# An order written by hand is changed: layer-norm powers, routing of a late chunk, the second layer's third chunk, and the last row's sums, in a two-layer attention and mixture-of-experts kernel

## The chip, the cores and the metric

One core of one Trainium2 chip. The metric is the device time of one execution in microseconds (us), the median of several runs of the same program.

## The reference, cut to what matters

Two layers over `x` of 32 sequences x 128 tokens x 128 features, with a context of 120 tokens per sequence. Each layer is a cross attention with 16 heads of width 8, gated by a tanh, and a mixture of 8 experts with 2 chosen for each token, gated as well.

```python
x = x + tanh(g_xattn[0]) * xattn0(layernorm(x), ctx, group_prob, mask, ...)
x = x + tanh(g_ffn[0])   * ffn0(layernorm(x), ...)    # routed: capacity per expert, tokens scattered to slots
x = x + tanh(g_xattn[1]) * xattn1(layernorm(x), ctx, mask, ...)
x = x + tanh(g_ffn[1])   * ffn1(layernorm(x), ...)    # every expert for every token, weighted by comb

# ffn0: pos = rank of the token among those of its expert; kept if pos < cap
dest = where(pos < cap, expert * cap + pos, dropped)
y = gelu(expert_in @ W1 + b1) @ W2 + b2 ; out = sum over 2 of gate * y[dest]
# ffn1: for e in experts: out += (a * sigmoid(b)) @ Wo ... * comb[e]
# layernorm: (x - mean) / sqrt(var + 1e-5)
```

## The kernel before, in words

**Tiles.** A row is one sequence (i from 0 to 31), a chunk is 4 rows (c from 0 to 7). `x` stays in SBUF throughout. Each of the five engines has its own program; semaphores alone tie them together, and every engine works through its program in order.

**Slots.** Attention of a layer is a loop over slots s (`attention`, SLOTS_MAIN = 136 of them). Slot s takes the scores of row s // 4, four heads at a time, into PSUM (PE, L557 and L560), the maxima (DVE, L1041), the exponentials (ACT, L856); three slots later the exponentials are turned (PE L569) and taken to SBUF (DVE L1051 or L1053, in layer 1 every fourth by ACT L864); later the weighted sums (PE L582), the inverse of the denominators, and their product (`scale`, L1071). Scores run for 128 slots, then the pipeline drains. After SLOTS_MAIN come the slots up to SLOTS_ALL, which hold only the tail of the last chunks, and in layer 1 the first units of the last stage.

All other work of a chunk hangs on slots. `behind(l, s)` of each engine compares the slot with tables. For the chunk P that is prepared for attention the offset is o = s - start_slot(l, P), in layer 1 zero for chunks 1 to 3 and 26 for chunk 4, and the table is HALF1, NEAR1, MID1, FAR1 or FAR2 (chunks 1, 1, 2, 3, 4). Its entries are: `stat` (mean and variance on DVE), `power` (`powers` on POOL: variance to the power -1/2 and a Newton step), `norm` (on DVE for chunks 1 to 3 of layer 1, there with its own Newton step `roots`; else on POOL), `turn` (PE) and `turned` (ACT), `q_project` (PE), `q_take` and `q_part0` (ACT), `q_left0`, `q_part1`, `q_left1` (POOL, or DVE for chunk 1), which split the queries in three bf16 parts, `q_out` (SP writes the parts to DRAM, three times) and `q_fetch` (SP reads them back in operand order). `k_fetch` is the same for keys, whose parts of layer 1 are made in layer 0's tail (`take_keys`, `split_keys`, SPLIT_KEYS_AT) and written by `keys_out`.

For the chunk j whose attention is done the offset is o = s - after_slot(j), with after_slot(j) = 16 j + 27, and the table is POST for j < 5 and TIGHT0 for chunks 5 to 7 of layer 0. Its entries are `stat`, `power`, `norm`, `turn`, `turned`, `gate` and `logits` (gate logits), `top` and `one_hot`, `exp`, `ranks` and `take_ranks` (the rank by a triangular matmul), `positions`, `slots` (addresses) and `send`: from there, one in each slot, 8 indirect DMAs on POOL (L1568) that scatter the chunk's rows to the experts' buffer in DRAM. In layer 0 chunks 6 and 7 have norm and slots on DVE, all others on POOL.

**Experts of layer 0** (`experts0`) are 24 jobs on PE. They begin when every send has landed (`e_fetch`). SP loads the weights of expert 0, of 1 and 2, and of 3 to 7 (`load_experts`), with `keys_out` of three sets of keys before the last of these. Results go to DRAM; `bring(i, j)` on POOL (L1587) gathers two rows per token back, through a ring of 8 (RING_Y), and `add_y(i)` on DVE (L1156, L1158) adds them to `x`. Rows 0 to 5 are done inside `experts0`; rows 6 and 7 are gathered before layer 1's attention and the others inside it, at `bring_slot(i)` and the slot behind it; they are added at `add_y_slot(i)`.

**The last stage** goes over 128 units (row i, pair p of experts, `expert1(w)`). PE makes 6 matmuls (L739 to L741), ACT the sigmoid (L988), DVE gate times value times weight into `ga` or `acc` (L1422), POOL adds `ga` to `acc` (L1657) and, after the fourth pair, folds its two halves into `total` (L1661); PE turns `total` (L747) and multiplies by Wo (L755), and DVE adds the row to `x` (L1404), which SP stores.

Of the kernel before, what the change touches and what calls it, by code (L numbers as in the profile page):

```python
# [11 lines left out]
HID1 = 256  # L12
# [119 lines left out]
def start_slot(l, P):  # L132
# [17 lines left out]
HALF1 = dict(turn=2, turned=3, q_project=5, q_take=6, q_part0=6, q_left0=7, q_part1=7, q_left1=8, q_out=(6, 7, 8), q_fetch=9)  # L150
NEAR1 = dict(NEAR, stat=6, power=6, norm=9, turn=11, turned=12, bias=20,
             q_project=14, q_take=15, q_part0=15, q_left0=15, q_part1=16, q_left1=16, q_out=(15, 16, 17), q_fetch=18)
MID1 = dict(k_project=6, k_take=7, k_part0=8, k_left0=9, k_part1=9, k_left1=10, k_out=(10, 12, 14), k_fetch=24,
            stat=15, power=15, norm=17, turn=18, turned=19, bias=30,
            q_project=21, q_take=22, q_part0=23, q_left0=23, q_part1=24, q_left1=24, q_out=(24, 25, 26), q_fetch=28)
FAR1 = dict(k_project=23, k_take=24, k_part0=25, k_left0=26, k_part1=26, k_left1=27, k_out=(28, 30, 32), k_fetch=36,
            stat=24, power=24, norm=26, turn=29, turned=30, bias=31,
            q_project=34, q_take=35, q_part0=36, q_left0=36, q_part1=37, q_left1=37, q_out=(38, 39, 40), q_fetch=43)
# [22 lines left out]
def bring_slot(i):  # L181

    c, b = divmod(i, CB)
    return {8: 0, 9: 7, 10: 9, 11: 11}[i] if c == 2 else {3: 13, 4: 21, 5: 29, 6: 37, 7: 52}[c] + 2 * b


def add_y_slot(i):

    c, b = divmod(i, CB)
    if c < 6:  # L190
        return {6: 6, 7: 6, 8: 11, 9: 13, 10: 14, 11: 15, 12: 21, 13: 22, 14: 23, 15: 24, 16: 29, 17: 30, 18: 31, 19: 32,
                20: 38, 21: 39, 22: 40, 23: 41}[i]
    return start_slot(1, c) - 8 + 2 * b

# [2 lines left out]
POST = dict(stat=0, power=1, norm=4, turn=12, turned=13, gate=16, logits=17, top=17, one_hot=18, exp=19,  # L197
            ranks=22, take_ranks=23, positions=23, slots=25, send=26, weigh=23, add_bo=26)

TIGHT0 = dict(stat=0, power=1, norm=4, turn=6, turned=7, gate=10, logits=13, top=13, one_hot=13, exp=14,  # L200
              ranks=15, take_ranks=17, positions=17, slots=17, send=18)
TIGHT = dict(stat=0, power=1, norm=4, turn=7, turned=8, gate=11, logits=12, top=12, one_hot=13, exp=14,
             ranks=16, take_ranks=17, positions=17, slots=18, send=19, weigh=17, add_bo=20)

# [3 lines left out]


def post_at(l, j):  # L210
    return POST if j < 5 else TIGHT0 if l == 0 else TIGHT6 if j == NCH - 2 else TIGHT

# [3 lines left out]
KEYS = NCH - 2  # L216
KEYS_AT = (3, 20)

SPLIT_KEYS_AT = {5: (0, 1), 8: (2,), 19: (3, 4, 5)}

ON_DVE = NCH - 2

# [24 lines left out]
def flamingo(nc, t, out, scratch):  # L247
# [761 lines left out]
    def vector_program(dve):  # L1009
# [250 lines left out]
        def behind(l, s):  # L1260
            for i in range(EARLY_ROWS, B):
                if l == 1 and s == add_y_slot(i):
                    add_y(i)
            if l == 1 and s == 36:
                scale_bo1()
            if l == 1 and s == HALF1["q_left0"]:
                left0(0, HALVED, 1)
            if l == 1 and s == HALF1["q_part1"]:
                part1(0, HALVED, 1)
            if l == 1 and s == HALF1["q_left1"]:  # L1270
                left1(0, HALVED, 1)
            for P in range(1, NCH):
                o, C, at = s - start_slot(l, P), l * NCH + P, prep_at(l, P)
                if not looped(l, P):
                    continue
                if o == at["stat"]:
                    stat_rows(0, C, l, P)
                if l == 1 and P in ON_DVE1:
                    if o == at["norm"]:
                        roots(0, C)  # L1280
                        normalise_rows(0, C, P)
                    if P == 1 and o == at["q_left0"]:
                        left0(0, C)
# [122 lines left out]
        def expert1(w):  # L1406
            i, c, b, p = of_unit(w)
            if b == 1 and p == 0 and c + 1 < NCH:
                low_rows(c + 1)
            if w < UNITS:  # L1410
                on.wait_ge(f_sig, w + 1)
                on.wait_ge(rt, step_count(NCH + c, 15))
                if p == 0:
                    dst = acc[:, i % R_ACC, :]
                    on.wait_ge(f_total, i - R_ACC + 1)
                else:
                    m = (PAIRS_E - 1) * i + p - 1
                    dst = ga[:, m % R_GA, :]
                    on.wait_ge(f_sum, m - R_GA + 1)
                for k in range(2):  # L1420
                    half = slice(k * HID1, (k + 1) * HID1)
                    dve.scalar_tensor_tensor(dst[:, half], ps[:, 2 * (w % R_UP) + k, 0:HID1], comb[:, c, b, 2 * p + k:2 * p + k + 1],  # L1422
                                             sg[:, w % R_SG, half], ALU.mult, ALU.mult).then_inc(f_gated, 1)
            i_down = row_behind(w, 2, 1)
            if i_down is not None:
                take_out(i_down)

# [35 lines left out]
    def gpsimd_program(pool):  # L1463
# [5 lines left out]
        def powers(who, n, h=0):  # L1469
# [8 lines left out]
            pool.tensor_tensor(r_s[:, 0, :], r_s[:, 4, :], half_c[:, 0:p], ALU.pow).then_inc(power, 1)  # L1478
            if newton_on_dve(who, n):
                return  # L1480
            y, t_, r, m_r = (r_s[:, j, :] for j in range(4))
# [4 lines left out]
            on.wait_ge(rstd, 6 * m + 2)  # L1486
            pool.tensor_scalar(t_, t_, -0.5, 1.5, ALU.mult, ALU.add).then_inc(rstd, 1)
            on.wait_ge(rstd, 6 * m + 3)
            pool.tensor_tensor(r, t_, y, ALU.mult).then_inc(rstd, 1)
            on.wait_ge(rstd, 6 * m + 4)  # L1490
            pool.tensor_scalar(t_, m_v[:, :, 0], -1.0, None, ALU.mult).then_inc(rstd, 1)
            on.wait_ge(rstd, 6 * m + 5)
            pool.tensor_tensor(m_r, t_, r, ALU.mult).then_inc(rstd, 1)

        def normalise_rows(who, n, c):
            slot, r_s = ln_slot(who, n), rs[:, who]
            on.wait_ge(ln_rstd[who], 6 * (n + 1))
            if who == 0:
                on.wait_ge(ln_T[0], n)
            elif n < NCH:  # L1500
                on.wait_ge(scatter[n % 2], 128 * (n // 2))
            else:
                on.wait_ge(scatter[n % 2], 128 * (NCH // 2))
                on.wait_ge(ln_T[1], n - 1)
            for b in range(CB):
                pool.tensor_scalar(xn[:, slot, b, :], x[:, c * CB + b, :], r_s[:, 2, b:b + 1], r_s[:, 3, b:b + 1], ALU.mult, ALU.add).then_inc(ln_norm[who], 1)

        def spread_v(l, i):
            U, (c, b) = l * B + i, divmod(i, CB)
# [80 lines left out]
        def behind(l, s):  # L1590
# [27 lines left out]
                    bring(i, s - bring_slot(i))  # L1618
            if l == 1 and (s - LAST_AT) % LAST_EVERY == 4 and 0 <= (s - LAST_AT) // LAST_EVERY < E:
                less_last((s - LAST_AT) // LAST_EVERY)  # L1620
            if l == 0 and s == 124:
                one_mask()
            if l == 0 and s % 16 == 2 and s // 16 + 1 < NCH:
                masks(s // 16 + 1)
            for j in range(NCH):
                o = s - after_slot(j)
                if o == post_at(l, j)["power"]:
                    powers(1, l * NCH + j)
                if o == post_at(l, j)["norm"] and (l == 1 or j < ON_DVE):
                    normalise_rows(1, l * NCH + j, j)  # L1630
                if l == 0 and j < ON_DVE and o == post_at(l, j)["slots"]:
# [17 lines left out]
        def expert1(w):  # L1649
            i, c, b, p = of_unit(w)  # L1650
            if w >= UNITS:
                return
            if p > 0:
                m = (PAIRS_E - 1) * i + p - 1
# [38 lines left out]
    def sync_program(sp):  # L1693
# [110 lines left out]
        def behind(l, s):  # L1804
# [30 lines left out]
            if l == 0 and s == 120:  # L1835
# [3 lines left out]
            if l == 1 and s == 24:  # L1839
# [181 lines left out]
```

## Time and profile before

| | |
|---|---|
| median of 3 runs | 927.73 us (926.29 to 928.19) |
| profiled execution, its own time | 927.35 us |
| its span | 925.6 us |
| mean granted TensorE clock | 0.952 of full speed |
| busy: PE, PE weight loads, DVE, ACT, POOL | 786.1, 619.9, 688.8, 608.2, 546.5 us |
| layer 0's attention and the tail of its routing | up to about 302 us |
| experts of layer 0 | 302 to 435 us |
| layer 1's attention | 435.7 to about 700 us |
| the last stage | about 700 us to the end |

PE is TensorE's matmuls, PEld its weight loads, DVE VectorE, ACT ScalarE, POOL GpSimd, SP SyncE. Times in rows are us from the start of the span. A queue with a q behind its name is the engine's sequencer, where DMAs are issued.

### The profile page before, as it was taken

The numbers are of one execution on the slowest core, as the hardware profiler recorded it, in microseconds if no ns is written. First come the engines' busy times: TensorE is split into PE (matmuls) and PEld (weight loads), VectorE is DVE, ScalarE is ACT, GpSimd is POOL, SyncE is SP. The second block draws the span as 40 slices with busy tenths as digits, with TensorE's granted clock in tenths as the row PEclk, the third lists the DMA queues.
The fourth block names the chain that finished last, engine by engine and source line by source line (L and its number), as shares of the span: only waits on it lengthen the run. The fifth ranks groups of instructions, "written<-read, shape, count | busy, mean of one in ns | idle before, by whom it ended". The sixth has DMA issues, their size and how long they took to land.

```text
span 925.6 us, 20429 instructions
## 1 busy us (share of the span) xinstructions
PE 786.1 (85%) x6554; PEld 619.9 (67%) x6554; DVE 688.8 (74%) x1980; ACT 608.2 (66%) x2582; POOL 546.5 (59%) x798
## 2 busy tenths in 40 slices
PE   2698998899973799998877789888978889999996
PEld 1466676676642799987555557656756768888885
DVE  5698899999987334454989799999897666666664
ACT  2498899889853445434976779799987444444442
POOL 6266578888677002030668887465324867777775
PEclk9899999999997799999988879999999999999998
DMA  6999975576248433225328365644100000000000
GB/s 163 241 267 239 268 230 154 126 172 149 61 98 311 124 112 94 73 75 127 80 66 160 102 128 132 148 112 135 46 14 23 24 23 24 24 23 13 12 1 23
DMA packets 85139, 101.68 MB, mean 110 GB/s; under 512 B 8448, under 2 KB 70853, under 8 KB 84360
## 3 DMA queue, kind: packets, MB, share of 16 engines
q1 hardware_dynamic: 80936, 92.13, 38.8%
q0 software_dynamic: 4096, 8.25, 3.6%
q8 instruction: 52, 0.85, 0.4%
q14 instruction: 55, 0.45, 0.2%
HBM read 63.32 MB, written 45.99 MB: 118 GB/s over the span
## 4 chain that ended last, share of the span: by engine, by line
PE 41%; DVE 25%; ACT 14%; issue 10%; POOL 8%; DMA 1%; SPq 0%; POOLq 0%; DVEq 0%; ACTq 0%
ACT exp L856 11%; PE psum L699 7%; PE psum L739 6%; PE psum L741 6%; PE psum L740 5%; DVE shift L1041 5%; DVE exp_T L1051 2%; PE psum L687 2%; DVE ln_stats L1023 2%; PE psum L582 2%; DVE exp_T L1053 2%; PE psum L569 2%; PE psum L688 2%; PE psum L689 2%; POOL scratch_xe L1568 2%
## 5 line engine op out<-in xcount | busy, mean ns | idle before, releaser
L856 ACT ACTIVATE exp<-psum,shift 128x120 f32<-128x120 f32 x1024 | 365.7, 433 | 72.9 <-DVE shift L1041 72.3
L856 ACT ACTIVATION_READ_ACCUMULATOR exp<-psum,shift 128x1 f32 x1024 | 272.0, 279 | 0.0
L569 PE MATMUL psum<-ident,exp 128*120 128x128 f32 x1024 | 163.8, 284 | 33.3 <-DVE exp_T L1053 19.1
L1041 DVE TENSOR_REDUCE shift<-psum 128x4 f32<-128x480 f32 x256 | 165.1, 646 | 28.0 <-PE psum L560 26.5
L1422 DVE SCALAR_TENSOR_TENSOR q_operand<-psum,comb,q_operand 128x256 f32<-128x256 f32 x256 | 111.5, 478 | 73.8 <-ACT q_operand L988 73.8
L1657 POOL TENSOR_TENSOR q_operand<-q_operand 128x512 f32<-128x512 f32 x96 | 126.5, 1318 | 58.6 <-DVE q_operand L1422 53.3
L569 PEld LDWEIGHTS psum<-ident,exp 128*120 128x120 f32 x1024 | 118.8, 142 | 52.9 <-DVE exp_T L1053 24.9
L988 ACT ACTIVATE q_operand<-psum 128x512 f32<-128x512 f32 x128 | 76.2, 599 | 114.9 <-PE psum L741 114.8
L1587 POOL DMA_INDIRECT got_rows<-scratch_y,slot_get x64 | 67.1, 1048 | 123.0 <-DMA scratch_y<-y_rows 106.6
L557 PE MATMUL psum<-neg_rows,const_bf 128*128 128x480 bf16 x256 | 98.4, 384 | 37.0 <-ACT exp L856 30.3
L560 PE MATMUL psum<-k_operand,q_operand 128*128 128x240 bf16 x512 | 97.9, 274 | 0.0
L1051 DVE TENSOR_TENSOR exp_T<-psum,group_T 120x512 f32<-120x512 f32 x128 | 85.1, 665 | 0.3 <-PE psum L569 0.2
L1568 POOL DMA_INDIRECT scratch_xe<-xn_rows,slot_put x64 | 65.8, 1029 | 19.5 <-issue 16.9
L560 PEld LDWEIGHTS psum<-k_operand,q_operand 128*128 128x128 bf16 x512 | 51.6, 101 | 35.9 <-issue 8.6
L582 PE MATMUL psum<-exp_T,v_spread 120*32 120x128 f32 x2048 | 73.6, 287 | 0.7 <-POOL v_spread L1514 0.7
L557 PEld LDWEIGHTS psum<-neg_rows,const_bf 128*128 128x128 bf16 x256 | 26.5, 103 | 68.7 <-ACT exp L856 54.3
L699 PE MATMUL psum<-w,q_operand 128*128 128x128 f32 (+1 forms) x576 | 69.1, 275 | 0.0
L699 PEld LDWEIGHTS psum<-w,q_operand 128*128 128x128 f32 (+1 forms) x576 | 66.9, 184 | 1.6 <-issue 0.7
L739 PE MATMUL psum<-w_T_split_soon,xn_T_high 128*128 128x512 f32 x160 | 67.0, 418 | 0.7 <-DVE q_operand L1422 0.7
L1053 DVE COPY exp_T<-psum 120x512 f32<-120x512 f32 x96 | 65.1, 679 | 0.9 <-PE psum L569 0.9
L582 PEld LDWEIGHTS psum<-exp_T,v_spread 120*32 120x32 f32 x2048 | 55.2, 114 | 12.9 <-issue 11.1
L741 PE MATMUL psum<-w_T_split_soon,xn_T_low 128*128 128x512 f32 x160 | 63.4, 396 | 0.0
(175 smaller groups left out, 1667.5 us busy)
## 6 DMA issues: line engine op xcount, KB each, us to landing
k_operand<-scratch_k SPq DMA_DIRECT2D x32, 360.0 KB, 6.5
q_operand<-scratch_q SPq DMA_DIRECT2D x30, 384.0 KB, 6.1
scratch_q<-parts SPq DMA_DIRECT2D x15, 384.0 KB
scratch_k<-parts SPq DMA_DIRECT2D x14, 360.0 KB, 4.7
scratch_xe<-in_zero_rows SPq DMA_DIRECT2D x8, 512.0 KB, 8.2
scratch_y<-in_zero_rows SPq DMA_DIRECT2D x8, 512.0 KB, 6.6
scratch_q<-parts SPq DMA_DIRECT2D x15, 256.0 KB
scratch_k<-parts SPq DMA_DIRECT2D x14, 240.0 KB, 4.5
```

The source lines that it names most:

```text
L557: pe.matmul(bank, ident_b, atts[l].neg[:, k, bb:bb + 1, :].broadcast_to([S, 4, S2]), start=True, stop=False)
L560: ins = pe.matmul(bank[:, 2 * u:2 * u + 2, :], qop[:, C % RING, pt, b * S:(b + 1) * S], kop[:, C % RING, pt, :, b * S2:(b + 1) * S2], star ...
L569: ins = pe.transpose(ps[0:S2, T_BANKS[G % 2], u * S:(u + 1) * S], atts[l].expS[:, G % RING_E, u, :], ident[:, :])
L582: ins = pe.matmul(sums[rows], vx[:, k2, h * 32:(h + 1) * 32], atts[l].expT[:, k2, h, :], start=(g == 0), stop=(g == 3), skip_group_check=True)
L699: ins = pe.matmul(bank[0:r_, s_ * D:(s_ + 1) * D], hT[:, n % 2, q, s_ * 128:s_ * 128 + r_], w2[:, e_, q, :], start=(q == 0), stop=(q == NC ...
L739: pe.matmul(bank, xh[:, c % 2, rows], vh, start=True, stop=False)
L741: pe.matmul(bank, xl[:, c % 2, rows], vh, start=False, stop=True).then_inc(f_up, 1)
L856: ins = act.activation(atts[l].expS[:, G % RING_E, u, :], ps[:, S_BANKS[G % 3], u * S2:(u + 1) * S2], ACT.Exp, bias=atts[l].shift[:, i % 2 ...
L1041: dve.tensor_reduce(atts[l].shift[:, i % 2, 4 * r:4 * r + 4], ps[:, S_BANKS[G % 3], 0:4 * S2].rearrange("p (h k) -> p h k", h=4), AX_X, AL ...
L1051: dve.tensor_tensor(dst, src, att0.gT[:, c % 2, b:b + 1, :].broadcast_to([S2, 4, S]), ALU.mult).then_inc(taken_v, 1)
L1422: dve.scalar_tensor_tensor(dst[:, half], ps[:, 2 * (w % R_UP) + k, 0:HID1], comb[:, c, b, 2 * p + k:2 * p + k + 1], sg[:, w % R_SG, half], ...
L1657: pool.tensor_tensor(acc[:, i % R_ACC, :], acc[:, i % R_ACC, :], ga[:, m % R_GA, :], ALU.add).then_inc(f_sum, 1)
```

## The change

Seven edits; no matmul or exponential changes.

1. `post_at`, TIGHT0 and the new table NEXT0: in layer 0 `power` stands at offset 0 for chunks 5 to 7 (1 before). Chunk 6 has its own table with turn 5, gate 8, logits and top 10, ranks 11, slots 13, send 17 (6, 10, 13, 15, 17, 18 before). On POOL the loop over `powers` now stands ahead of the loop with norm, slots and sends, for both layers.
2. SPLIT_KEYS_AT: key set 2 is split with sets 3 to 5, behind chunk 7's slots, and not ahead of chunk 7's logits.
3. `one_mask` at slot 116 (124), its load at slot 110 (120).
4. Layer 1, chunk 2: k_fetch at slot 1 (24), stat and power 12 (15), norm 14 (17), q_part0 22 (23). Rows 9 to 11 are brought at slots 2, 4, 7 (7, 9, 11), chunk 3's from 11 (13), chunk 4's from 20 (21); rows 8 to 11 are added at 7, 8, 9, 11 (11, 13, 14, 15).
5. `vbo` and `vo` are loaded at slot 31 (24), `scale_bo1` stands at 37 (36).
6. POOL's `powers` ends two small instructions sooner (no product of mean and rstd); `normalise_rows` on POOL subtracts the mean and multiplies.
7. The last unit's addition and the fold of row 31 are on DVE; POOL leaves that unit out.

```diff
-MID1 = dict(k_project=6, ..., k_out=(10, 12, 14), k_fetch=24,
-            stat=15, power=15, norm=17, turn=18, turned=19, bias=30,
-            q_project=21, q_take=22, q_part0=23, q_left0=23, q_part1=24, ...)
+MID1 = dict(k_project=6, ..., k_out=(10, 12, 14), k_fetch=1,
+            stat=12, power=12, norm=14, turn=18, turned=19, bias=30,
+            q_project=21, q_take=22, q_part0=22, q_left0=23, q_part1=24, ...)
 def bring_slot(i):
-    return {8: 0, 9: 7, 10: 9, 11: 11}[i] if c == 2 else {3: 13, 4: 21, 5: 29, 6: 37, 7: 52}[c] + 2 * b
+    return {8: 0, 9: 2, 10: 4, 11: 7}[i] if c == 2 else {3: 11, 4: 20, 5: 29, 6: 37, 7: 52}[c] + 2 * b
 def add_y_slot(i):
-        return {6: 6, 7: 6, 8: 11, 9: 13, 10: 14, 11: 15, 12: 21, ...
+        return {6: 6, 7: 6, 8: 7, 9: 8, 10: 9, 11: 11, 12: 21, ...
-TIGHT0 = dict(stat=0, power=1, norm=4, turn=6, turned=7, gate=10, logits=13, top=13, one_hot=13, exp=14,
+TIGHT0 = dict(stat=0, power=0, norm=4, turn=6, turned=7, gate=10, logits=13, top=13, one_hot=13, exp=14,
               ranks=15, take_ranks=17, positions=17, slots=17, send=18)
+NEXT0 = dict(stat=0, power=0, norm=4, turn=5, turned=6, gate=8, logits=10, top=10, one_hot=10, exp=11,
+             ranks=11, take_ranks=13, positions=13, slots=13, send=17)
 def post_at(l, j):
-    return POST if j < 5 else TIGHT0 if l == 0 else TIGHT6 if j == NCH - 2 else TIGHT
+    return POST if j < 5 else (NEXT0 if j == NCH - 2 else TIGHT0) if l == 0 else TIGHT6 if j == NCH - 2 else TIGHT
-SPLIT_KEYS_AT = {5: (0, 1), 8: (2,), 19: (3, 4, 5)}
+SPLIT_KEYS_AT = {5: (0, 1), 19: (2, 3, 4, 5)}
@@ vector_program, expert1
+            if w == UNITS - 1:
+                m = (PAIRS_E - 1) * i + p - 1
+                on.wait_ge(f_gated, 2 * w + 2)
+                on.wait_ge(f_sum, m)
+                dve.tensor_tensor(acc[:, i % R_ACC, :], acc[:, i % R_ACC, :], ga[:, m % R_GA, :], ALU.add).then_inc(f_sum, 1)
+                on.wait_ge(f_sum, m + 1)
+                on.wait_ge(f_turn, i - 1)
+                dve.tensor_tensor(total[:, i % 2, :], acc[:, i % R_ACC, 0:HID1], acc[:, i % R_ACC, HID1:2 * HID1], ALU.add).then_inc(f_total, 1)
@@ gpsimd_program, powers and normalise_rows
-            pool.tensor_tensor(r, t_, y, ALU.mult).then_inc(rstd, 1)
-            on.wait_ge(rstd, 6 * m + 4)
-            pool.tensor_scalar(t_, m_v[:, :, 0], -1.0, None, ALU.mult).then_inc(rstd, 1)
-            on.wait_ge(rstd, 6 * m + 5)
-            pool.tensor_tensor(m_r, t_, r, ALU.mult).then_inc(rstd, 1)
+            pool.tensor_tensor(r, t_, y, ALU.mult).then_inc(rstd, 3)
-                pool.tensor_scalar(xn[:, slot, b, :], ..., r_s[:, 2, b:b + 1], r_s[:, 3, b:b + 1], ALU.mult, ALU.add)...
+                pool.tensor_scalar(xn[:, slot, b, :], ..., mv[:, who, b, 0:1], r_s[:, 2, b:b + 1], ALU.subtract, ALU.mult)...
@@ gpsimd_program, behind
-            if l == 0 and s == 124:
+            if l == 0 and s == 116:
                 one_mask()
+            for j in range(NCH):
+                if s - after_slot(j) == post_at(l, j)["power"]:
+                    powers(1, l * NCH + j)
             for j in range(NCH):
                 o = s - after_slot(j)
-                if o == post_at(l, j)["power"]:
-                    powers(1, l * NCH + j)
                 ...
@@ gpsimd_program, expert1
+            if w == UNITS - 1:
+                return
@@ sync_program, behind: mask1 at slot 110 (120), vbo and vo at slot 31 (24)
```

## Rows read from the trace of the kernel before

**Rows 1.** A stretch of layer 1's start: length, busy (instructions) by engine, clock, DMA.

```profile
core 0: us, PE busy (x) PEld busy (x) DVE busy (x) ACT busy (x) POOL busy (x), PEclk, DMA share, GB/s
501.70:517.50 15.80, 10.34 (x117) 7.23 (x116) 10.61 (x26) 10.92 (x54) 13.37 (x25) 0.96 0.28 55
```

**Rows 2.** Timeline of PE, layer 1: start, duration, line, operation, [idle before <- releaser].

```profile
470.44 1.09 PE L503 MATMUL psum<-ident,xn_rows 128*128 128x128 f32 x4 [3.12 <-DVE xn_rows L1184]
...
479.72 0.37 PE L557 MATMUL psum<-neg_rows,const_bf 128*128 128x480 bf16 x1
...
515.86 0.84 PE L503 MATMUL psum<-ident,xn_rows 128*128 128x128 f32 x4 [3.49 <-POOL xn_rows L1506]
```

**Rows 3.** Timeline of DVE, maxima of layer 1's slots 19, 22, 32 and 38.

```profile
472.36 0.66 DVE L1041 TENSOR_REDUCE shift<-psum 128x4 f32<-128x480 f32 x1 [1.08 <-PE psum L560]
...
478.64 0.66 DVE L1041 TENSOR_REDUCE shift<-psum 128x4 f32<-128x480 f32 x1 [1.01 <-PE psum L560]
...
501.68 0.66 DVE L1041 TENSOR_REDUCE shift<-psum 128x4 f32<-128x480 f32 x1 [1.02 <-PE psum L560]
...
517.54 0.66 DVE L1041 TENSOR_REDUCE shift<-psum 128x4 f32<-128x480 f32 x1 [5.09 <-PE psum L560]
```

**Rows 4.** Timeline of POOL, layer 1's start.

```profile
444.72 1.01 POOL L1587 DMA_INDIRECT got_rows<-scratch_y,slot_get  x1 [0.30 <-issue]
...
446.81 0.23 POOL L1476 TENSOR_SCALAR ln_rstd<-ln_mean_var 128x4 f32<-128x4 f32 x1 [0.75 <-DVE ln_mean_var L1027]
...
483.03 1.15 POOL L1519 TENSOR_TENSOR full<-full,parts 128x512 f32<-128x512 f32 x1 [4.49 <-ACT parts L828]
...
498.48 0.24 POOL L1491 TENSOR_SCALAR ln_rstd<-ln_mean_var 128x4 f32<-128x4 f32 x1
...
507.83 0.24 POOL L1476 TENSOR_SCALAR ln_rstd<-ln_mean_var 128x4 f32<-128x4 f32 x1
...
513.97 1.74 POOL L1506 TENSOR_SCALAR xn_rows<-x_rows,ln_rstd 128x128 f32<-128x128 f32 x4
```

**Rows 5.** Timeline of SP's DMA issues, layer 1's start.

```profile
470.00 0.84 SPq L1755 DMA_DIRECT2D q_operand<-scratch_q  x2
...
483.41 2.08 SPq L1767 DMA_DIRECT2D k_operand<-scratch_k  x2
...
494.20 0.83 SPq L1755 DMA_DIRECT2D q_operand<-scratch_q  x2
```

**Rows 6.** Timeline of POOL, the tail of layer 0's routing.

```profile
258.87 0.53 POOL L1545 TENSOR_SCALAR neg_rows<-mask_in 128x120 bf16<-128x120 uint8 x1
...
275.41 0.24 POOL L1476 TENSOR_SCALAR ln_rstd<-ln_mean_var 128x4 f32<-128x4 f32 x1 [0.38 <-DVE ln_mean_var L1027]
...
277.74 1.09 POOL L1568 DMA_INDIRECT scratch_xe<-xn_rows,slot_put  x1 [0.96 <-DVE slot_weight L1201]
...
290.28 0.97 POOL L1568 DMA_INDIRECT scratch_xe<-xn_rows,slot_put  x1 [1.68 <-DVE slot_weight L1201]
```

**Rows 7.** The chain that ended last, same tail: start, duration, what.

```profile
274.06 4.68 DMA scratch_xe<-xn_rows,slot_put
...
300.06 2.17 DMA scratch_xe<-xn_rows,slot_put
```

**Rows 8.** Timeline of DVE, same tail.

```profile
264.58 0.16 DVE L1167 TENSOR_TENSOR ln_rstd<-ln_rstd 128x4 f32<-128x4 f32 x1 [0.33 <-POOL ln_rstd L1478]
...
281.58 0.65 DVE L1238 TENSOR_TENSOR got_rows<-got_rows 128x480 f32<-128x480 f32 x1
...
284.99 0.18 DVE L1083 COPY r_logits<-psum 128x32 f32<-128x32 f32 x1
```

**Rows 9.** The chain that ended last, last row.

```profile
917.29 1.25 POOL q_operand L1657
...
919.40 0.70 PE psum L747 x2
```

**Rows 10.** Timeline of DVE, two additions of the sizes of the last row.

```profile
448.12 0.42 DVE L1210 TENSOR_TENSOR full<-full,parts 128x256 f32<-128x256 f32 x1 [0.26 <-ACT parts L828]
...
675.44 0.69 DVE L1399 TENSOR_TENSOR xn_T_low<-xn_T,xn_T_high 128x512 fp32r<-128x512 f32 x1 [1.24 <-ACT xn_T_high L978]
```

More of the change, by code:

```diff
@@ L152 @@
              q_project=14, q_take=15, q_part0=15, q_left0=15, q_part1=16, q_left1=16, q_out=(15, 16, 17), q_fetch=18)
-MID1 = dict(k_project=6, k_take=7, k_part0=8, k_left0=9, k_part1=9, k_left1=10, k_out=(10, 12, 14), k_fetch=24,
-            stat=15, power=15, norm=17, turn=18, turned=19, bias=30,
-            q_project=21, q_take=22, q_part0=23, q_left0=23, q_part1=24, q_left1=24, q_out=(24, 25, 26), q_fetch=28)
+MID1 = dict(k_project=6, k_take=7, k_part0=8, k_left0=9, k_part1=9, k_left1=10, k_out=(10, 12, 14), k_fetch=1,
+            stat=12, power=12, norm=14, turn=18, turned=19, bias=30,
+            q_project=21, q_take=22, q_part0=22, q_left0=23, q_part1=24, q_left1=24, q_out=(24, 25, 26), q_fetch=28)
 FAR1 = dict(k_project=23, k_take=24, k_part0=25, k_left0=26, k_part1=26, k_left1=27, k_out=(28, 30, 32), k_fetch=36,
@@ L190, in add_y_slot @@
     if c < 6:
-        return {6: 6, 7: 6, 8: 11, 9: 13, 10: 14, 11: 15, 12: 21, 13: 22, 14: 23, 15: 24, 16: 29, 17: 30, 18: 31, 19: 32,
+        return {6: 6, 7: 6, 8: 7, 9: 8, 10: 9, 11: 11, 12: 21, 13: 22, 14: 23, 15: 24, 16: 29, 17: 30, 18: 31, 19: 32,
                 20: 38, 21: 39, 22: 40, 23: 41}[i]
@@ L1263, in behind @@
                     add_y(i)
-            if l == 1 and s == 36:
+            if l == 1 and s == 37:
                 scale_bo1()
@@ L1480, in powers @@
                 return
-            y, t_, r, m_r = (r_s[:, j, :] for j in range(4))
+            y, t_, r = (r_s[:, j, :] for j in range(3))
             on.wait_ge(power, 2 * m + 2)
@@ L1505, in normalise_rows @@
             for b in range(CB):
-                pool.tensor_scalar(xn[:, slot, b, :], x[:, c * CB + b, :], r_s[:, 2, b:b + 1], r_s[:, 3, b:b + 1], ALU.mult, ALU.add).then_inc(ln_norm[who], 1)
+                pool.tensor_scalar(xn[:, slot, b, :], x[:, c * CB + b, :], mv[:, who, b, 0:1], r_s[:, 2, b:b + 1], ALU.subtract, ALU.mult).then_inc(ln_norm[who], 1)
         def spread_v(l, i):
@@ L1620, in behind @@
                 less_last((s - LAST_AT) // LAST_EVERY)
-            if l == 0 and s == 124:
-                one_mask()
             if l == 0 and s % 16 == 2 and s // 16 + 1 < NCH:
                 masks(s // 16 + 1)
+            if l == 0 and s == 116:
+                one_mask()
+            for j in range(NCH):
+                if s - after_slot(j) == post_at(l, j)["power"]:
+                    powers(1, l * NCH + j)
             for j in range(NCH):
                 o = s - after_slot(j)
-                if o == post_at(l, j)["power"]:
-                    powers(1, l * NCH + j)
                 if o == post_at(l, j)["norm"] and (l == 1 or j < ON_DVE):
@@ L1834, in behind @@
                     load_group(s // 16 + 1)
-            if l == 0 and s == 120:
+            if l == 0 and s == 110:
                 sp.dma_start(mask1[:], t["mask1"]).then_inc(mask_in, 16)
@@ L1838, in behind @@
                 clear_spares(0, SPOILT)
-            if l == 1 and s == 24:
+            if l == 1 and s == 31:
                 sp.dma_start(vbo[:], t["f1_bo"].partition_broadcast(S)).then_inc(ld_bo1, 16)
```

## The prediction, made before the kernel was run

> **What bounds the kernel now.** I read the page first (busy shares, clock by slice), then the chain that ended last, in three places: the end of layer 0's attention, the first 40 slots of layer 1's attention, and the last row. There the timelines of PE, DVE, POOL and SP say what each wait is for. No engine bounds the whole. Layer 0's attention runs at the pace of ACT's exponentials and DVE; its routing ends on POOL's sends; the experts of layer 0 and the last stage are PE's; layer 1's attention is DVE's and ACT's. The exception is layer 1's beginning. Between 501.70 and 517.50 us DVE was busy for 10.61 of 15.80 us [rows 1], and that hole is one wait: slot 38's maxima stood 5.09 us for PE [rows 3], which stood 3.49 us for POOL's normalised rows of chunk 4 [rows 2], which came at 513.97 because POOL had worked from 483.03 on without waiting for another engine [rows 4]. Three smaller DVE waits lie ahead of it: 1.08 us at slot 19, after PE had stood 3.12 us for chunk 2's rows, 1.01 us at slot 22, in PE's slow stretch after that, and 1.02 us at slot 32, whose scores wait for chunk 2's queries, fetched at 494.20 [rows 2, 3, 5].
>
> **Layer 1, chunk 2 sooner.** No work is added on DVE: add_y of rows 8 to 11 stands at slots 7, 8, 9, 11 for 11, 13, 14, 15, chunk 2's statistics at 12 for 15, its normalising at 14 for 17. PE still turns the chunk at slot 18, and now the rows are there. What it costs: POOL takes four more gathers (rows 9 and 10) ahead of chunk 1's powers, 1.31 us each (1.01 and an issue gap of 0.30), so these powers start about 4.5 us after 446.81, near 451.3, and end near 452.6 [rows 4]. DVE wanted them at 451.5 and now has two more additions in front, which wait for their own gathers. I put the new wait at 0.9 us (bounds 0 and 2.5). DVE is nearly full up to slot 18, so chunk 2's part is cheap only there: DVE's gain by slot 22 is 1.08 + 1.01 + about 0.6 of small gaps in PE's slow stretch, less 0.9: 1.8 us.
>
> Chunk 2's first part on ACT moves one slot forward (22 for 23). Slots 19 to 32 take 501.68 - 472.36 = 29.32 us for 13, 2.26 each [rows 3]; the slots around 22 are shorter and I take 1.7. So POOL's left0, which had waited 4.49 us for it, starts 1.8 + 1.7 = 3.5 us sooner, near 479.5 [rows 4]. From there to chunk 4's normalising POOL needed 513.97 - 483.03 = 30.94 us. Taken out: one gather, since chunk 4's gathers start at slot 20 for 21 and a third one falls into the wait (1.31), and in two powers (chunk 0's second norm, chunk 4's) the two last small steps, 0.57 a pair [rows 4]. That leaves 28.5 us, so POOL could be there at 508.0. But chunk 4's powers, at 507.83 before, need DVE's statistics of slot 32, which ended at about 506.3, 1.5 us ahead of them. With DVE 1.8 us sooner, 2.8 us if slot 32's wait also goes, they start at 503.5 to 504.5, and chunk 4's normalising comes at 509.1 to 510.1: 3.9 to 4.9 us sooner. I take 4.6, because the queries' chain is helped at two more places: the k fetch (2.08 us of SP's queue) and the two loads of the last stage no longer stand in SP's queue between the parts of these queries [rows 5]. The k fetch goes to slot 1, beside the gathers for rows 6 and 7; DVE takes these at slot 6, and what it may wait there is inside the 2.5 above. Bounds of the term: 1.5 us if DVE gains nothing (only the slack at chunk 4's statistics is used), and 5.09 + 1.02 + 1.08 + 1.01 = 8.2 us if all four waits vanish. Behind slot 38 DVE waits little, so a gain there stays.
>
> **Layer 0's routing.** POOL had done one_mask at 258.87, 0.80 us with its gaps, between sends; at slot 116 it lies under a wait for chunk 4's positions. Against that, chunk 6's powers now stand ahead of two sends and of chunk 5's slots, and DVE's statistics for them end at 258.4, when POOL has been there since 257.2. POOL so loses 1.2 and wins 0.8; chunk 5's sends start 0.3 us later. Chunk 6 is normalised only 0.33 us sooner, since DVE had waited no longer for its powers [rows 8]. Its turn on PE at slot 128 for 129 stands ahead of row 31's turns, and its logits, top two and one-hot on DVE (2.0 us) ahead of row 31's scale. Followed through the slots, chunk 7's rows are added 1.3 us later. POOL's powers of chunk 7, still ahead of chunk 6's sends, start at 276.7 for 275.41, and these sends at 278.3 for 277.74 [rows 6], though chunk 6's slots are ready at 274.4. Chunk 7's normalising had waited for a scatter until 278.84 and hardly moves [rows 7].
>
> Then the gain: one set of keys of three no longer stands ahead of chunk 7's logits. A set takes 1.70 us (281.58 to 283.28), so the logits come at 283.3 for 284.99 [rows 8] and the slots 1.65 us sooner. The first send of chunk 7 stood 1.68 us for them at 290.28 [rows 6]; now chunk 6's sends end at 289.2 and it starts at 289.5. That is -0.8 us on the sends. On the other side the third set, and behind it SP's load of experts 3 to 7 (2.5 MB), comes 4 us later, so the loads run until 299 to 301 and meet the last sends. The last send took 2.17 us to land, and chunk 5's last, in the middle of loads, 4.68 us [rows 7]. I take a loss of 0.4 of these 2.51 us: net -0.4 us, bounds -0.8 and +1.7.
>
> The Trainium skill, DMA: Bandwidth & Descriptors, section Latency and other measured facts, gives HBM access as 0.2 us on average and 2 us at high load, and the 2.51 us between the two landings agree in size. By it the last send would be late by almost the full difference if loads are still running, which is the fourth rival below.
>
> **Small powers and chunk 7 of layer 1.** Each norm that POOL finishes loses two steps, 0.57 us. Most lie beside other work. In layer 1's last norm they are on the chain (716.6 to 724, POOL's sums behind them); 0.5 us, bounds 0 and 0.6.
>
> **Last row.** Before, POOL added the last unit from 917.29 (1.25 us) and folded it, and PE turned at 919.40 [rows 9]. DVE is idle then. It can start when POOL's addition of the unit ahead ends, about 917.2; a 128x512 addition takes 0.69 us and a 128x256 one 0.42 [rows 10], with 0.1 us of semaphores: PE at 918.4. That is 0.95 us, with nothing behind to hide it (bounds 0.6 and 1.2). The fold needs the turn of row 30, which is long done.
>
> **Sum** against the profiled execution's own 927.35 us (span 925.6 and 1.75 around it): 927.35 - 4.6 - 0.4 - 0.5 - 0.95 = 920.9. It was 0.38 under the median of the three runs, 927.73, so I forecast 921.3 us. A change under 0.2%, 1.9 us, could not be told from none.
>
> **Rivals.**
> 1. *Forecast* (0.54): the four terms, 918.5 to 923.5.
> 2. *DVE was the bound at layer 1's start* (0.17). It was nearly full from 479 to 501, and the same work in another order gains nothing; only the slack of 1.5 us ahead of chunk 4 is used. For: DVE's idle time up to slot 18 is small. Against: four waits that name PE. 921.3 + 3.1 = 924.4 us.
> 3. *A hidden transfer* (0.03): q and k of chunk 2 had been in time and slot 32's wait stays; 1 us less: 922.3.
> 4. *The late load of experts* (0.06) delays the last send by the whole 2.51 us: 921.3 + 2.1 = 923.4 us.
> 5. *Slower* (0.10): the second half of chunk 1's queries comes too late. POOL's gathers delay its powers by 4.5 us; DVE, ACT and SP pass that on through slots 9 to 16. Before, the fetch was issued at 470.0 and landed about 476.1, 3.6 us ahead of slot 24's scores at 479.72 [rows 2, 5]. If the k fetch and the gathers add their 2.5 us, it lands at 483.1, slot 24 is 3.4 us late and the gain behind it is gone: 927.7 - 1.85 + 3.4 = 929.3 us. It decides from a lateness of 7 us on; I see 1.3 us, as DVE catches up where the additions left.
> 6. *No net change* (0.10): new waits at slots 6 to 9 eat layer 1's gain, 4.6 us, and little else moves: 926 to 929 us, mostly within 1.9 us of the median (0.08), else above it (0.02).
>
> Faster: 0.54 + 0.17 + 0.03 + 0.06 = 0.80; the same 0.08; slower 0.10 + 0.02 = 0.12. Range: 917.7 with all four waits of DVE gone (8.2 for 4.6), and 917.0 with the small terms at their better bounds too; upward to 927.0, which takes in rivals 2 to 4 and the nearer part of 6. Outside are rival 5 and the rest of 6, some 0.17.
>
> **What would show it.** Right: PE's wait for DVE's chunk 2 rows gone; POOL's first left0 of the chunk near 479.5; chunk 4's rows near 509.5 and slot 38's maxima near 512.5; chunk 7's first send near 289.5, its last landing near 302; PE's last turn about 1 us nearer to the unit before. Wrong: DVE standing several us at slots 6 to 9 or PE at slot 24; slot 38 still waiting 5 us; experts starting later than 303.

## The result, and the profile after

The change made the kernel slower: 941.23 us median of 8 runs (938.62 to 944.33) against 927.63 us before (8 runs, 926.29 to 928.19), a ratio of 1.0151 with a 95% interval of [1.0136, 1.0166]. The forecast was 921.3 us in a range of 917.0 to 927.0. The profiled execution took 945.62 us, its span 943.8 us.

The head of the page of the kernel after. DVE, ACT and PE have the work they had (693.1, 609.3 and 787.8 us busy against 688.8, 608.2 and 786.1). POOL has 50 instructions fewer (748 for 798) and 22.1 us **more** busy time (568.6 for 546.5), although the change took two small steps out of each of its norms.

```profile
PE 787.8 (83%) x6554; PEld 621.8 (66%) x6554; DVE 693.1 (73%) x1982; ACT 609.3 (65%) x2582; POOL 568.6 (60%) x748
```

Which POOL instruction grew: the costliest groups, shapes kept apart (count | busy us, mean ns of one | idle time ahead of them), of before and then of after.

```profile
L1506 POOL TENSOR_SCALAR xn_rows<-x_rows,ln_rstd 128x128 f32<-128x128 f32 x96 | 42.3, 455 | 0.9 <-issue 0.2
```

```profile
L1513 POOL TENSOR_SCALAR xn_rows<-x_rows,ln_mean_var,ln_rstd 128x128 f32<-128x128 f32 x96 | 75.8, 800 | 5.0 <-DMA scratch_xe<-xn_rows,slot_put 4.4
```

Two things differ. One normalise takes 800 ns for 455, and there is a new wait, 4.4 us in all, for a scatter of the routing.

**Where the time went.** Starts of the same instructions in both profiled executions: the first turn of the experts of layer 0, which waits for the last send, at 318.25 us for 305.02 (+13.2); slot 8 of layer 1's attention at 466.67 for 448.79 (+17.9); slot 36 at 523.39 for 509.79 (+13.6); slot 44 at 549.90 for 534.05 (+15.9); slot 127 at 715.90 for 696.91 (+19.0); the last Wo product at 940.03 for 920.65 (+19.4). So two thirds were lost ahead of the experts, and the rest in layer 1's attention, where the gain was forecast. This execution was itself 4.4 us above the median of its kernel, and the 3.1 us between slots 44 and 127 stand in no trace of a part of the change, so they may be its own.

POOL's timeline of after, in the second half of layer 0's attention: the last two sends of chunk 2, chunk 4's normalising, chunk 3's first send, and chunk 5's normalising.

```profile
208.11 0.98 POOL L1575 DMA_INDIRECT scratch_xe<-xn_rows,slot_put  x1 [0.30 <-issue]
...
212.61 1.11 POOL L1575 DMA_INDIRECT scratch_xe<-xn_rows,slot_put  x1 [0.52 <-issue]
...
216.71 3.15 POOL L1513 TENSOR_SCALAR xn_rows<-x_rows,ln_mean_var,ln_rstd 128x128 f32<-128x128 f32 x4 [2.98 <-DMA scratch_xe<-xn_rows,slot_put]
...
226.73 1.10 POOL L1575 DMA_INDIRECT scratch_xe<-xn_rows,slot_put  x1 [0.36 <-issue]
...
244.33 3.15 POOL L1513 TENSOR_SCALAR xn_rows<-x_rows,ln_mean_var,ln_rstd 128x128 f32<-128x128 f32 x4 [1.45 <-DMA scratch_xe<-xn_rows,slot_put]
```

The chain that ended last, of after, over that stretch. It runs through POOL and through the landing of one send; before, the same stretch of the chain was DVE's maxima and copies up to 213.7 us and ACT's exponentials behind them.

```profile
209.81 1.10 POOL ln_rstd L1489
...
212.09 0.52 issue
212.61 3.92 DMA scratch_xe<-xn_rows,slot_put
...
216.71 0.81 POOL xn_rows L1513
...
217.52 2.34 POOL xn_rows L1513 x3
```

Layer 1 of after, three timelines at the places of [rows 2 to 4]: DVE (the addition at slot 6, slot 38's maxima), POOL (chunk 2's first part, chunk 4's rows), PE (its turns of chunk 2 and chunk 4).

```profile
461.99 0.45 DVE L1159 SCALAR_TENSOR_TENSOR x_rows<-got_rows,slot_weight,x_rows 128x128 f32<-128x128 f32 x1 [3.93 <-DMA got_rows<-scratch_y,slot_get]
...
533.56 0.66 DVE L1044 TENSOR_REDUCE shift<-psum 128x4 f32<-128x480 f32 x1 [7.45 <-PE psum L563]
```

```profile
498.20 1.16 POOL L1526 TENSOR_TENSOR full<-full,parts 128x512 f32<-128x512 f32 x1 [4.53 <-ACT parts L831]
...
528.34 3.15 POOL L1513 TENSOR_SCALAR xn_rows<-x_rows,ln_mean_var,ln_rstd 128x128 f32<-128x128 f32 x4
```

```profile
486.35 0.60 PE L506 MATMUL psum<-ident,xn_rows 128*128 128x128 f32 x4
...
531.63 1.09 PE L506 MATMUL psum<-ident,xn_rows 128*128 128x128 f32 x4 [5.79 <-POOL xn_rows L1513]
```

PE's wait of 3.12 us for chunk 2's rows is gone, as foreseen. But DVE stood 3.93 us at slot 6, the first part still waited 4.53 us for ACT, chunk 4's four rows take 3.15 us for 1.74, and slot 38 waits 7.45 us for 5.09.

The chain over the last row, after, which answers to [rows 9]:

```profile
936.92 0.89 DVE q_operand L1425 x2
937.81 0.02 issue
937.83 0.70 DVE q_operand L1432
938.54 0.02 issue
938.56 0.44 DVE gated_sum L1435
938.99 0.04 issue
939.04 0.45 PE psum L750 x2
```

### The profile page after: what moved, and what is told of

Read it like the earlier page. It is cut to its first block, busy times and chain, and to the rows that moved or that the text cites. A ratio compares the mean times of both kernels' runs of the same rounds, so it can differ in the third digit from the quotient of the medians.

```text
span 943.8 us, 20405 instructions
## 1 busy us (share of the span) xinstructions
PE 787.8 (83%) x6554; PEld 621.8 (66%) x6554; DVE 693.1 (73%) x1982; ACT 609.3 (65%) x2582; POOL 568.6 (60%) x748
## 4 chain that ended last, share of the span: by engine, by line
PE 39%; DVE 21%; POOL 15%; ACT 11%; issue 10%; DMA 3%; SPq 0%; POOLq 0%; DVEq 0%; ACTq 0%
ACT exp L859 8%; PE psum L702 7%; PE psum L742 5%; PE psum L744 5%; PE psum L743 5%; DVE shift L1044 4%; POOL scratch_xe L1575 4%; POOL xn_rows L1513 3%; DVE exp_T L1056 2%; PE psum L690 2%; PE psum L692 2%; PE psum L691 2%; POOL got_rows L1594 2%; DVE ln_stats L1026 2%; PE psum L585 1%
## 5 line engine op out<-in xcount | busy, mean ns | idle before, releaser
L859 ACT ACTIVATION_READ_ACCUMULATOR exp<-psum,shift 128x1 f32 x1024 | 275.7, 284 | 0.0
L1513 POOL TENSOR_SCALAR xn_rows<-x_rows,ln_mean_var,ln_rstd 128x128 f32<-128x128 f32 x96 | 75.8, 800 | 5.0 <-DMA scratch_xe<-xn_rows,slot_put 4.4
```

The lines of the kernel that those rows point to most:

```text
L859: ins = act.activation(atts[l].expS[:, G % RING_E, u, :], ps[:, S_BANKS[G % 3], u * S2:(u + 1) * S2], ACT.Exp, bias=atts[l].shift[:, i % 2 ...
L1513: pool.tensor_scalar(xn[:, slot, b, :], x[:, c * CB + b, :], mv[:, who, b, 0:1], r_s[:, 2, b:b + 1], ALU.subtract, ALU.mult).then_inc(ln_n ...
```

## The experiments

Each is compared with the kernel before on the same chip; the ratio is to that kernel, with its 95% interval.

**Edit 6 alone, and everything but edit 6.**

```diff
 only_norm: before, with edit 6          all_but_norm: after, without edit 6
```

> The kernel before with edit 6 alone (subtract, multiply in POOL's normalise_rows, two small steps fewer in powers). Theory A, after the traces of both kernels (POOL's 96 normalisings take 0.80 us each instead of 0.44): this alone costs 12 us or more of the 13.6, 939 to 942 us. Theory B (the new order of slots is what costs, the longer normalising lies mostly beside other work): within 4 us of before, 926 to 932.

> The changed kernel with edit 6 alone taken back. Theory A: faster than before, as the record's terms without the small powers say, 921 to 924 us. Theory B: still slow, 935 us or more. A middle result, 925 to 930, would say that the new order brings little or costs a little itself.

only_norm: 932.71 us, ratio 1.0076 [1.0057, 1.0095]. all_but_norm: 932.83 us, 1.0067 [1.0047, 1.0087]. Neither theory held: edit 6 costs 7 us and not 12, and the rest costs nearly as much. The loss falls into two parts of nearly equal size, which add up (1.0143 against 1.0151).

Where edit 6 costs is seen in the trace of only_norm. Eight normalise instructions of two norms, one behind the other on POOL, there and then before:

```profile
181.93 6.25 POOL L1502 TENSOR_SCALAR xn_rows<-x_rows,ln_mean_var,ln_rstd 128x128 f32<-128x128 f32 x8
```

```profile
181.63 3.47 POOL L1506 TENSOR_SCALAR xn_rows<-x_rows,ln_rstd 128x128 f32<-128x128 f32 x8
```

Before, the chain that ended last ran from 178 to 212 us through DVE, ACT and PE; in only_norm it runs through POOL alone, and slot 96 of layer 0 comes 3.15 us later. The experts' first turn stands at 308.92 us for 305.02. In layer 1 PE waits 5.12 us for chunk 4's rows (3.49 before), and slot 44 stands at 540.23 for 534.05.

**Edit 6: which operation.** One execution each, with edits in powers and normalise_rows on POOL; each keeps the number of small steps.

```diff
 sub_mult_rs                      r_s[3] = mean
+x, r_s[:, 3], r_s[:, 2], ALU.subtract, ALU.mult
 add_mult_rs                      r_s[3] = -mean
+x, r_s[:, 3], r_s[:, 2], ALU.add, ALU.mult
 mult_sub_rs                      r_s[3] = mean * rstd
+x, r_s[:, 2], r_s[:, 3], ALU.mult, ALU.subtract
```

> The kernel before, POOL's normalise_rows as subtract then multiply, but with the mean copied to the tile that held the second operand before; number and kind of the small steps as before. If the operation is what costs, one takes 0.80 us; if it is the operand's tile (stride of two elements), 0.44 us.

> The same with the negated mean: add then multiply. If the order (multiplication not first) is what costs, 0.80 us; if it is the subtraction, 0.44 us.

> The same as before but multiply then subtract (mean times rstd subtracted). If the order is what costs, 0.44 us and the time of before; if it is the subtraction, 0.80 us and some 12 us more.

Their groups of the normalise, in that order:

```profile
L1506 POOL TENSOR_SCALAR xn_rows<-x_rows,ln_rstd 128x128 f32<-128x128 f32 x96 | 75.8, 799 | 1.0 <-DMA scratch_xe<-xn_rows,slot_put 0.2 <-issue 0.2
```

```profile
L1506 POOL TENSOR_SCALAR xn_rows<-x_rows,ln_rstd 128x128 f32<-128x128 f32 x96 | 42.4, 459 | 0.8 <-issue 0.2
```

```profile
L1506 POOL TENSOR_SCALAR xn_rows<-x_rows,ln_rstd 128x128 f32<-128x128 f32 x96 | 75.9, 802 | 1.3 <-DMA scratch_xe<-xn_rows,slot_put 0.5 <-issue 0.2
```

The three executions took 934.76, 928.34 and 932.75 us. Neither the order of the two operations nor the tile that holds the mean matters: a subtraction in either place makes the instruction 0.80 us, and the same computation with the mean negated first is 0.46 us. For 96 of them that is 33.5 us of POOL's time (75.8 - 42.3), against 48 small steps taken out.

**Edits 1 to 3, 4 and 5, and 7, each alone.**

```diff
 only_route: edits 1, 2, 3       only_layer1: edits 4, 5       only_last: edit 7
```

> The kernel before with edits 1 to 3 alone (powers ahead, chunk 6's routing closer, one key set later, the mask earlier). The record says 0.4 us faster (bounds 0.8 faster, 1.7 slower), 927.2; first send of chunk 7 near 289.5, last landing near 302.

> The kernel before with edits 4 and 5 alone (layer 1's chunk 2 sooner). The record's term without the small powers' 1.14 us says 3 to 4 us faster than before, 923.5 to 925; the record's second rival says 1.5 us, 926; its slower rival says 929.

> The kernel before with edit 7 alone (last row's sums on DVE). The record says 0.95 us faster, 926.7, with PE's last turn 1 us nearer to the unit before it. The rival that this end is hidden by the store of the rows before says 0.

only_route 933.45 us, 1.0079 [1.0061, 1.0096]; only_layer1 925.42 us, 0.9991 [0.998, 1.0003]; only_last 924.78 us, 0.9977 [0.9965, 0.9989]. The second part of the loss lies in the routing's edits. Layer 1's, the largest term of the forecast, gain nothing that can be told; the last row gains 2.1 us.

**The routing taken apart.** First only chunk 5's powers, at offset 0 ahead of chunk 3's last two sends; and edits 1 to 3 with chunk 5's powers at offset 2.

```diff
 power5_alone, for chunk 5 of layer 0 only
+if s == after_slot(5): powers(1, 5)     # ahead of the loop with sends
 route_5late, edits 1 to 3 and
+dict(TIGHT0, power=2) if l == 0 and j == 5
```

> The kernel before with one move alone: in layer 0 chunk 5's powers at slot 107, ahead of chunk 3's last two sends, instead of slot 108, behind them. Theory A, from the trace with edits 1 to 3: the sends end later, the normalising on POOL must wait for the last one to land in DRAM (it reads out of the buffer that it writes), PE's turn of slot 113 stalls; 3.5 to 5 us slower than before. Theory B (what costs in edits 1 to 3 is chunk 6's closer routing in the drain): within 1 us of before.

> Edits 1 to 3 with chunk 5's powers at slot 109, so behind chunk 3's last send as before. Theory A: 4 us of the 6.7 go away, 929 us; what is left is chunk 6's closer routing, with the first send of chunk 6 later than before by 2 us. Theory B: nearly all of the 6.7 stays, 933.

power5_alone: 927.74 us, 0.9987 [0.9977, 0.9996], so my theory that this one move was the cause fell. route_5late: 931.43 us, 1.0035 [1.0022, 1.0047], between its two theories: a little under half of the loss was still there. In its trace POOL still waited 2.90 us for a send ahead of chunk 4's normalising, at 214.25, and PE 2.45 us for chunk 5's rows. I then made the three pieces of edits 1 to 3 one by one.

```diff
 powers_ahead: TIGHT0 power 0, and for all chunks of both layers on POOL
+for j: powers       # ahead of the loop with norm, slots, sends
 next0_alone: the table NEXT0 for chunk 6       keys_mask: edits 2 and 3
```

> Edit 1 without its table NEXT0: powers at offset 0 for chunks 5 to 7 of layer 0, and the loop over powers ahead of the loop with norms, slots and sends, for every chunk of both layers; everything else as before. Edits 1 to 3 together cost 6.7 us, and moving chunk 5's powers alone cost nothing. Theory A: the powers of every chunk now stand ahead of a send, so POOL's sends come 1 to 3 us later from chunk 2 on, chunk 3's last scatter lands late and the normalising of chunk 5 waits for it: 2 to 5 us slower. Rival B: the powers are not the cause, the closer table for chunk 6 is: within 1 us of before. Rival C: the late set of keys and the experts' weights behind it are the cause: within 1 us of before here.

> Only the table NEXT0 for chunk 6 of layer 0 (power 0, turn 5, gate 8, logits and top 10, ranks 11, slots 13, send 17), with the order of the loops as before. Theory B: chunk 6's turn and its logits on PE and DVE stand ahead of the last row's work, chunk 7's addition comes later and the drain is longer: 2 to 5 us slower. Rivals A (powers ahead) and C (late set of keys): within 1 us of before.

> Only edits 2 and 3: the third set of keys split behind chunk 7's slots, the one mask at slot 116 with its load at 110. Theory C: the experts' weights behind the third set load under the last sends, which land up to 2.5 us later than before, while chunk 7's first send comes up to 1.7 us sooner: 0 to 2 us slower. By A and B: 0 to 1 us faster, since the logits of chunk 7 come sooner.

powers_ahead: 933.08 us, 1.0078 [1.006, 1.0096]. next0_alone: 927.6 us, 1.0024 [1.0011, 1.0037]. keys_mask: 924.76 us, 0.9995 [0.9981, 1.0009]. The order of the powers makes nearly all of the loss. POOL in powers_ahead, chunk 4: the last small step of the powers, chunk 2's last send behind them, and the normalising.

```profile
208.33 0.20 POOL L1493 TENSOR_TENSOR ln_rstd<-ln_rstd 128x4 f32<-128x4 f32 x1
209.04 1.11 POOL L1568 DMA_INDIRECT scratch_xe<-xn_rows,slot_put  x1 [0.51 <-issue]
212.38 1.94 POOL L1506 TENSOR_SCALAR xn_rows<-x_rows,ln_rstd 128x128 f32<-128x128 f32 x4 [2.23 <-DMA scratch_xe<-xn_rows,slot_put]
```

The same work before: send, powers, normalising.

```profile
205.30 0.99 POOL L1568 DMA_INDIRECT scratch_xe<-xn_rows,slot_put  x1 [0.17 <-issue]
206.37 0.30 POOL L1476 TENSOR_SCALAR ln_rstd<-ln_mean_var 128x4 f32<-128x4 f32 x1
...
209.64 1.74 POOL L1506 TENSOR_SCALAR xn_rows<-x_rows,ln_rstd 128x128 f32<-128x128 f32 x4
```

Chunk n's normalised rows take the buffer of chunk n - 2, so `normalise_rows` waits until all of that chunk's sends have landed. Before, the last send was issued at 205.30, and the powers (206.37 to 209.6) ran while it travelled. With the powers ahead, nothing is left between send and normalising: POOL stands 2.23 us. Chunk 4 is normalised at 212.38 for 209.64, chunk 3's first send starts 2.9 us later (221.19 for 218.26), and chunk 5 pays again, on top of that debt. Its row in powers_ahead, and PE's turn of it:

```profile
239.69 1.74 POOL L1506 TENSOR_SCALAR xn_rows<-x_rows,ln_rstd 128x128 f32<-128x128 f32 x4 [1.80 <-DMA scratch_xe<-xn_rows,slot_put]
```

```profile
241.58 1.08 PE L503 MATMUL psum<-ident,xn_rows 128*128 128x128 f32 x4 [3.27 <-POOL xn_rows L1506]
```

Before, that turn stood at 238.66 without a wait for POOL. In power5_alone chunk 5's normalising waited too, 1.44 us, but came at 235.82 (235.06 before), for chunk 4's had not been delayed: PE did not wait for it and nothing was lost. That is why this one move cost nothing and the loop over all chunks 7.1 us. DVE's maxima of slot 114 in powers_ahead:

```profile
243.50 0.66 DVE L1041 TENSOR_REDUCE shift<-psum 128x4 f32<-128x480 f32 x1 [4.61 <-PE psum L560]
```

From slot 94 to slot 113 the maxima stand within 0.5 us of where they stood before; slot 114 comes 3.7 us later (before, it started at 239.77 after a wait of 0.87), slot 118 5.7 us later. The moved powers of chunks 6 and 7 stand at slots 123 and 139, so this part is not theirs. In the tail POOL then stands 2.54 us for chunk 6's statistics with two sends behind it. The first experts' turn is at 312.46 in powers_ahead (305.02 before): the loss is there in whole.

next0_alone shows a smaller one. Chunk 6's first send comes sooner (276.92 for 277.74), but its turn and logits stand ahead of row 31's work; chunk 7's powers come at 278.76 (275.41 before) and stand ahead of the second send, and the last send starts at 301.85 for 300.06. keys_mask changes nothing that can be told.

**Layer 1: the fetch of keys.** Edits 4 and 5 with k_fetch back at slot 24.

```diff
-k_out=(10, 12, 14), k_fetch=1,
+k_out=(10, 12, 14), k_fetch=24,
```

> Edits 4 and 5 with the k fetch back at slot 24. Theory A, from the trace with edits 4 and 5: DVE's wait of 3.4 us at slot 6 came from the k fetch at slot 1, beside which a gather took 6.9 us to land instead of 3.3; without it 2 to 3 us faster than with it, 922.5 to 923.5. Rival: the gathers of rows 9 and 10 ahead of the powers make the wait, then nothing changes, 925.4. Second rival: the fetch at slot 24 delays chunk 2's queries by as much, also 925.

layer1_klate: 925.8 us, 0.9977 [0.9965, 0.9988]. Two rows of the DMA issues of 434 to 445 us in only_layer1 (count, KB each, median us from issue to landing), and the DVE row of slot 6 there:

```profile
k_operand<-scratch_k SPq DMA_DIRECT2D x2, 360.0 KB, 5.5
...
got_rows<-scratch_y,slot_get POOLq DMA_INDIRECT x6, 6.9
```

```profile
447.77 0.35 DVE L1156 SCALAR_TENSOR_TENSOR x_rows<-got_rows,slot_weight,x_rows 128x128 f32<-128x128 f32 x1 [3.36 <-DMA got_rows<-scratch_y,slot_get]
```

The same view of before:

```profile
got_rows<-scratch_y,slot_get POOLq DMA_INDIRECT x6, 3.3
```

Beside the fetch the gathers took 6.9 us to land for 3.3, and DVE stood 3.36 us. With the fetch at slot 24 this wait is gone (slot 8 at 449.19; 452.33 in only_layer1). In the time this does not show: the intervals of the two kernels overlap. Slot 38's maxima waited 5.17 us in layer1_klate as before, for POOL's first part of chunk 2 still started only at 482.74, after 4.53 us for ACT; but chunk 4's rows and slot 38 both come sooner than before (513.97 and 517.54):

```profile
512.19 1.74 POOL L1506 TENSOR_SCALAR xn_rows<-x_rows,ln_rstd 128x128 f32<-128x128 f32 x4
```

```profile
516.00 0.66 DVE L1041 TENSOR_REDUCE shift<-psum 128x4 f32<-128x480 f32 x1 [5.17 <-PE psum L560]
```

**Two causes undone.** The changed kernel with the old order of the powers and the old normalising.

```diff
 two_undone: after, and
-for j: powers       # ahead of the loop
-x, mean, r_s[:, 2], ALU.subtract, ALU.mult
+x, r_s[:, 2], r_s[:, 3], ALU.mult, ALU.add
```

> The changed kernel with two things undone: POOL's powers stand where they stood before (behind the sends of their slot, chunks 5 and 7 of layer 0 at offset 1), and POOL's normalising has its old form, multiply then add, with its two small steps. All else is as changed: NEXT0 for chunk 6, keys and one mask, layer 1's chunk 2, the last row. Theory: the order of the powers and the subtraction are the two causes. What is left are parts measured alone at +2.2 us (NEXT0, 1.0024), -0.5 (keys and mask, 0.9995), -0.8 (layer 1, 0.9991) and -2.1 (last row, 0.9977): -1.2 us, so a ratio of 0.9987, within 0.996 and 1.001, where the changed kernel had 1.0151. Rival: the parts spoil each other (chunk 2's order in layer 1 after a later start, chunk 6's routing), and over 3 us of loss stay: 1.003 or more.

two_undone: 925.19 us, 0.9985 [0.9976, 0.9994], where 0.9987 was expected. Taking these two out takes the whole loss away, and no loss is seen from the parts left being together.

**A version that beats both.** Edits 4, 5 and 7, k_fetch at slot 14, and POOL's normalising as add and multiply with the negated mean, which takes one small step out. No edits 1 to 3.

```diff
+k_fetch=14
+pool.tensor_scalar(m_r, m_v[:, :, 0], -1.0, None, ALU.mult).then_inc(rstd, 2)
+x, r_s[:, 3], r_s[:, 2], ALU.add, ALU.mult
```

> The kernel before with edits 4 and 5 but the k fetch at slot 14, with edit 7, and with POOL's normalising as add then multiply, which needs one small step instead of two. From the single runs: 2 for the last row, 3 to 4 for layer 1, 0 to 1 for the small steps: 920 to 922 us, faster than both kernels.

combined: 924.23 us, 0.996 [0.9947, 0.9973]. That is 3.7 us faster, where 5 to 7 were expected. In its trace slots 0 and 44 of layer 1 both stand 1.7 us ahead of before, so edits 4 and 5 had gained nothing up to there; the distance from row 30's Wo product to the last one is 2.9 us, as in only_last.

## Why the prediction was wrong, step by step

**Small powers: the step that failed first.** The prediction counted what edit 6 removes, two steps or 0.57 us in each norm, and wrote "0.5 us, bounds 0 and 0.6". The four normalise instructions changed in the same edit, and the sum has no term for them; it went on with 1.74 us for four, as [rows 4] have it. They take 3.15 us. No row of before showed POOL subtracting a value per row, so the cost was unknown and wanted bounds on both sides. Measured: 1.0076, about 7 us slower, not 0.5 faster. It is on the path in layer 0, where in only_norm the chain runs through POOL for over 30 us, and in layer 1, where four of them stand ahead of a waiting PE (5.12 us in only_norm, 5.79 after, 3.49 before).

**Layer 0's routing.** The prediction read edit 1 as chunk 6's powers ahead of two sends, 1.2 us of POOL's time. It missed that the loop moves the powers of all chunks (chunks 2 to 5 are not in it), and that a moved step also leaves a place: the powers had covered the landing of the send that the next step waits for. The term was -0.4 us with bounds -0.8 and +1.7; edits 1 to 3 measured 1.0079, some 7 us. The parts that were worked out came nearer the mark: in keys_mask the stand of 1.68 us ahead of chunk 7's first send [rows 6] shrinks to 0.77, and the experts' first turn comes 4.85 us after the last send's start, against 4.96 before: the late loads cost nothing there. But chunk 7's eight sends spread over 10.72 us for 9.78, which took back what the earlier start had won. "Chunk 7's rows are added 1.3 us later" by NEXT0 was too little: that addition starts at 276.60 in next0_alone, at 273.25 before. So the fourth rival, late loads, explains none of the loss (0.9995).

**Layer 1, chunk 2.** PE's wait for chunk 2's rows went, as said. The new wait, "0.9 us (bounds 0 and 2.5)", was 3.36 us, all at slot 6, because the fetch was priced by its place in SP's queue and not by what it does to the gathers beside it. And with that wait gone DVE still gained nothing by slot 20: in layer1_klate it stands at 475.74 us for 474.02 before. The same additions lie ahead of it in both kernels, but at slots 9 and 11 DVE now stood 0.66 and 1.14 us for the gathers, which eats the 1.08 of slot 19. Slot 32 is at 501.30 for 501.68. So POOL's first part came 0.3 us sooner (482.74 for 483.03), not 3.5.

What the term did bring lies on POOL. Chunk 4's gathers begin a slot sooner, and between the first part and the next full powers POOL issues five gathers for six, the 1.31 us that the sum had taken out. With the 0.3 us that makes chunk 4's rows 1.8 us sooner, and slots 44 and 127 as well (532.27 for 534.05, 695.15 for 696.91). This is about the size that rival 2 left of the term, 1.5 us, but not by its mechanism: the slack of 1.45 us between DVE's statistics and chunk 4's powers is there before and in layer1_klate alike. Measured: 0.9991, no change that can be told, for -4.6 us; with the fetch late 0.9977, 2.1 us.

**Last row.** Right in mechanism, the term too small: the distance from row 30's Wo product to the last one went from 4.1 us (916.54 to 920.65) to 2.9 us (916.94 to 919.85) in only_last, 1.2 us, the upper bound given. The runs have 0.9977, 2.1 us with an interval of 1.0 to 3.2 (0.11% and 0.35% of 927).

**The rivals** had a slower case of 0.10, PE waiting at slot 24 for chunk 1's queries. That did not happen in the changed kernel; in layer1_klate PE waited 0.5 us for queries, once. Both causes lay in places that the sum had priced at almost nothing, so no rival named them.

What stays open: why a subtraction takes POOL 0.34 us more; whether the early fetch costs time as well as the wait at slot 6; and why the NEXT0 loss of next0_alone (1.0024) does not show beside powers_ahead in only_route (1.0079 for both).

## What to carry to other kernels

When an edit replaces an instruction, price the new one even where it looks the same: name the row of that engine with that operation, and if there is none, bound it from both sides. When a step is moved ahead, ask what it was covering in its old place: a transfer issued just before it and awaited just behind it was hidden by it. And a moved line in a loop over chunks moves for every chunk.

## What the runs showed of the hardware

On POOL a TENSOR_SCALAR of 128x128 f32 with two operations and one value per row took 455 to 459 ns with multiply and add in either order, and 799 to 802 ns with a subtraction in either place. On DVE the same subtraction and multiplication, four of them in a row, took 1.11 to 1.32 us in the kernel before (five times from 265 us on), against 3.15 us on POOL. Four scatters for which POOL waited had landed 2.25, 2.60, 3.16 and 3.92 us after their start. Gathers of 128 rows landed in a median of 6.9 us with two fetches of 360 KB beside them and in 3.3 us without. An addition of gathered rows on DVE (128x128 f32, L1156 or L1158) mostly takes 0.35 us; the eight of before that took more than 0.8 us, up to 1.99, all lay beside a 128x512 addition or subtraction on POOL.
